# A 32-batch attention and feed-forward kernel: contexts in halves, a mask moved to VectorE, statistics spread out, first stages of a pass reordered

## What was changed

It makes these moves, within a pass unless said otherwise:

- `context(b, g)` becomes two halves of two key blocks each, and halves of the first two contexts alternate with halves of the transposed scores of pairs 4 and 6; ACT's exponentials wait for a half instead of a whole context.
- The third mask of each pair (the last key block) goes from POOL to DVE as a predicated copy of zeros.
- The row sums of the next batch's statistics, in one block after head 10, go one by one behind heads 9 to 12, and the moments behind head 13.
- PE does the second half of the values before the context rows, and the second projection of queries (`project_qk(b, 1, 0)`) and keys (`project_qk(b, 1, 1)`) on either side of `context_transposes`; on ACT and DVE the eviction of those queries (`q_hi`, `q_lo`) comes ahead of that of the transposed contexts (`round_banks`, `rest_of_banks`).
- Heads 8 and 12 are doubled up with heads 7 and 11 between the `up` products; heads 14 and 15 sit between `down` parts, and two `down` parts go between the first transposed scores.
- The high half of the next input (`nT_h`) is copied by DVE instead of ACT; POOL's `norm1` comes after a store instead of before.

```diff
 MAX_AT = 5
-SCORES_AT = ((0, 0), (0, 1), (0, 2), (0, 3))
-STATS_AT = 10
+TWO_AT = (3, 6)
+STATS_FROM = 9
...
+        zeros = v_ones[:, 0, NH * VW:NH * VW + 1].broadcast_to([P, P])
...
@@ -601,9 +603,8 @@
                     apart(pool, "Pool")
                     blocks = probs[:, p % 4, 0:12 * P].rearrange("p (a h q) -> p a h q", h=2, q=P)
                     same, after = blocks[:, :, 0, :], blocks[:, :, 1, :]
-                    last = probs[:, p % 4, 12 * P:14 * P].rearrange("p (a q) -> p a q", q=P)
-                    for part, n, sign in ((same, 6, 1), (last, 2, 1), (after, 6, -1)):
+                    for part, n, sign in ((same, 6, 1), (after, 6, -1)):
                         done = nc.gpsimd.affine_select(
                             out=part, in_=part, compare_op=ALU.is_ge, fill=0.0,
                             base=0 if sign == 1 else WINDOW - P, pattern=[[0, n], [sign, P]],
@@ -623,11 +624,11 @@
                 norm2(c)
                 residual2(c)
                 residuals(b, c, d)
-                if ahead:
-                    norm1(b + 1)
                 next_rows(c)
                 if d is not None:
                     store(d, 1)
+                if ahead:
+                    norm1(b + 1)
                 masks(b)
                 store(c, 0)
             def exps(b, p):
                 for kc in range(NT):
                     until(act, sT_ready, b, NT * p + kc + 1)
-                    if kc == 0 and p >= 4 and p % 2 == 0:
-                        until(act, ctx_ready, b, p // 2 - 1)
+                    if kc % 2 == 0 and p >= 4 and p % 2 == 0:
+                        until(act, ctx_half, b, p - 4 + kc // 2 + 1)
                     n = 4 * P if kc < NT - 1 else 2 * P
                     nc.scalar.activation(probs[:, p % 4, 4 * P * kc:4 * P * kc + n], score_bank[kc][:, 0:n],
                                          ACT.Exp, scale=SCALE).then_inc(exp_done, 1)
@@ -735,10 +736,11 @@
                 if b is not None:
                     values(b, 0)
                     values(b, 1)
+                if b is not None:
+                    q_hi(b, 1)
                 if c is not None:
                     round_banks(c, cT_ready, mix_bank, cn_h, cTh_done)
                 if b is not None:
-                    q_hi(b, 1)
                     k_hi(b, 1)
                 if c is None:
                     act.wait_ge(loaded, 16 * NLOAD)
@@ -757,15 +759,12 @@
                         exps(b, p)
                         if p == 0:
                             max_out(b, 1)
-                        if ahead and p == (NPAIR - 1 if c is None else 1):
-                            round_banks(b + 1, nT_ready, input_bank, nT_h, nTh_done)
                 if ahead:
                     q_hi(b + 1, 0)
                     k_hi(b + 1, 0)
...
-            def stats(b):
-                until(dve, x_loaded, b, 16)
-                for t in range(NT):
-                    nc.vector.bn_stats(stats1[:, t, :], x_in[:, t, :]).then_inc(bn1_step, 1)
+            def row_sums(b, t):
+                if t == 0:
+                    until(dve, x_loaded, b, 16)
+                    apart(dve, "DVE")
+                nc.vector.bn_stats(stats1[:, t, :], x_in[:, t, :]).then_inc(bn1_step, 1)
+            def row_moments(b):
                 for t in range(NT):
                     until(dve, bn1_step, b, t + 1)
                     apart(dve, "DVE")
...
@@ -983,12 +985,25 @@
                     until(dve, ctxq_ready, c, t + 1)
                     heads = score_bank[t][:, :].rearrange("p (h w) -> p h w", w=32)
                     nc.vector.reciprocal(inv_sum[:, t, :].unsqueeze(2), heads[:, :, 0:1]).then_inc(inv_step, 1)
-                for t in range(NT):
-                    heads = score_bank[t][:, :].rearrange("p (h w) -> p h w", w=32)
                     until(dve, inv_step, c, t + 1)
                     nc.vector.tensor_tensor(ctxn[:, t, :].rearrange("p (h d) -> p h d", d=HD), heads[:, :, 1:VW],
                                             inv_sum[:, t, :].unsqueeze(2).broadcast_to([P, NH, HD]), ALU.mult)\
                         .then_inc(ctxn_done, 1)
+            def input_parts(b):
+                for k in range(KD):
+                    until(dve, nT_ready, b, k + 1)
+                    nc.vector.tensor_copy(nT_h[:, k, :], input_bank[k][:, :]).then_inc(nTh_done, 1)
+                rest_of_banks(b, input_bank, nT_h, nTh_done, nT_l, nTl_done)
+            def last_masks(b, p):
+                until(dve, exp_done, b, NT * (p + 1))
+                apart(dve, "DVE")
+                last = probs[:, p % 4, 12 * P:14 * P].rearrange("p (a q) -> p a q", q=P)
+                nc.vector.copy_predicated(last, wraps[:, :].unsqueeze(1).broadcast_to([P, 2, P]),
+                                          zeros[:, :].unsqueeze(1).broadcast_to([P, 2, P])).then_inc(last_ready, 1)
             def q_lo(b, g):
                 until(dve, qkh_done, b, 3 * g + 2)
@@ -1063,7 +1078,7 @@
                                         rest.rearrange("p t d -> p (t d)"), ALU.add).then_inc(y_done, 1)
             def save_ctx(b, g):
-                until(dve, ctx_ready, b, g + 1)
+                until(dve, ctx_half, b, 2 * g + 2)
                 nc.vector.tensor_copy(ctxT[:, g, :], mix_bank[g % 2][:, :]).then_inc(ctx_saved, 1)
             def bias_rows():
@@ -1084,15 +1099,17 @@
                     output_bias()
                 if c is not None:
                     normalise(c)
+                if b is not None:
+                    q_lo(b, 1)
+                if c is not None:
                     rest_of_banks(c, mix_bank, cn_h, cTh_done, cn_l, cTl_done)
                 if b is not None:
-                    q_lo(b, 1)
+                    k_lo(b, 1)
                 if c is not None:
                     after_attention(c, 0)
                     after_attention(c, 1)
                     aggregate2(c)
                 if b is not None:
-                    k_lo(b, 1)
                     for h in range(LOW_AT):
                         head_max(b, h)
                 if c is None:
@@ -1110,37 +1127,48 @@
                             max_split(b, 0)
                             if c is None:
                                 hidden_bias()
-                        if h == STATS_AT and ahead:
-                            stats(b + 1)
+                        if ahead and STATS_FROM <= h < STATS_FROM + NT:
+                            row_sums(b + 1, h - STATS_FROM)
+                        if ahead and h == STATS_FROM + NT:
+                            row_moments(b + 1)
                     max_split(b, 1)
                 if c is None:
                     route_choice()
-                if c is not None:
+                if c is not None and b is None:
                     outputs(c, 0)
-                if b is None:
                     dve.wait_ge(x2_free, LEAD + NB)
                     outputs(c, 1)
                     bias_rows()
                 if b is not None:
+                    last_masks(b, 0)
+                    last_masks(b, 1)
+                    if c is not None:
+                        outputs(c, 0)
                     if ahead and c is not None:
-                        rest_of_banks(b + 1, input_bank, nT_h, nTh_done, nT_l, nTl_done)
+                        input_parts(b + 1)
+                    last_masks(b, 2)
+                    last_masks(b, 3)
                     save_ctx(b, 0)
                     if c is None:
                         route_starts()
+                    last_masks(b, 4)
+                    last_masks(b, 5)
                     save_ctx(b, 1)
                     if c is None:
                         route_slots()
+                    last_masks(b, 6)
+                    last_masks(b, 7)
                     save_ctx(b, 2)
                     if c is None:
                         route_table()
                     if ahead:
                         if c is None:
-                            rest_of_banks(b + 1, input_bank, nT_h, nTh_done, nT_l, nTl_done)
+                            input_parts(b + 1)
                         q_lo(b + 1, 0)
                         k_lo(b + 1, 0)
                     save_ctx(b, 3)
...
@@ -1422,12 +1450,12 @@
                 if t % 2 and part == 3:
                     last.then_inc(down_ready, 1)
-            def scores_T(b, p):
-                if p % 4 == 0:
+            def scores_T(b, p, kcs=range(NT)):
+                if p % 4 == 0 and kcs[0] == 0:
                     until(pe, max_rows[p // 4], b, 32)
-                for kc in range(NT):
+                for kc in kcs:
                     if p == 0:
                         until(pe, max_done, b, NH - 1 + kc // 2)
                     else:
@@ -1438,14 +1466,16 @@
                        k_stack[0:MAX_ROW + 2, p, P * kc:P * kc + P], q_pad[0:MAX_ROW + 2, p, :, P * kc:q1],
                        start=True, stop=True).then_inc(sT_ready, 1)
-            def context(b, g):
```

(109 more changed lines are left out.)

## The program it belongs to

```python
x = x + attn_ref(layernorm(x), ...)          # 32 x 512 x 256
    h = layer_norm(x, ln1_w, ln1_b)
    q, k, v = h @ Wq + bq, h @ Wk + bk, h @ Wv + bv        # 16 heads of 16
    scores = einsum('blhd,bmhd->bhlm', q, k) * scale + bias # row l sees l-128..l
    ctx = einsum('bhlm,bmhd->blhd', softmax(scores), v)
    x = x + ctx @ Wo + bo
    x = x + gelu(layer_norm(x, ln2_w, ln2_b) @ W1 + b1) @ W2 + b2   # 256 -> 1024 -> 256
x = x + ffn_ref(layernorm(x), ...)           # one of 8 matrices (256 x 256) for each position
```

## Baseline

| quantity | value |
|---|---|
| time, median of 3 runs | 2617.17 us (2616.39 to 2618.79) |
| profiled execution: own time / span of the trace | 2612.98 us / 2611.2 us |
| granted TensorE clock, mean of the span | 0.976 |
| busy: PE, weight loads, DVE, ACT, POOL | 2415.5, 1907.4, 1513.2, 1133.8, 1352.9 us |
| PE's share of the chain that ended last | 77% |

### Profiler output for the unedited kernel

One profiled execution on the slowest core, in us unless ns is written; L12 is line 12 of the kernel. 1 busy time (PEld: TensorE's weight loads), 2 busy tenths in 40 slices (PEclk: granted clock), 3 DMA queues, 4 the chain that ended last, 5 costly groups with the idle time before them and its releaser, 6 DMA issues.

```text
span 2611.2 us, 52425 instructions
## 1 busy us (share of the span) xinstructions
PE 2415.5 (93%) x15748; PEld 1907.4 (73%) x15749; DVE 1513.2 (58%) x4324; ACT 1133.8 (43%) x2136; POOL 1352.9 (52%) x1845
## 2 busy tenths in 40 slices
PE   6799999999999999999999999999999999997998
PEld 5577777777777777777777777777777777776776
DVE  5556666655555566665555556666555555653564
ACT  1344433444444444434444444443444444443664
POOL 2355544555545554455554455544555445552676
PEclk7799999999999999999999999999999999998999
DMA  5224444443343344444433434444443434343552
GB/s 153 40 70 87 93 98 97 94 94 88 79 83 76 79 92 98 98 97 94 93 81 76 80 83 85 95 98 97 94 92 83 82 83 83 83 83 118 172 191 104
DMA packets 149707, 245.98 MB, mean 94 GB/s; under 512 B 35234, under 2 KB 90914, under 8 KB 149666
## 3 DMA queue, kind: packets, MB, share of 16 engines
q1 hardware_dynamic: 136996, 211.93, 37.8%
q0 software_dynamic: 12672, 33.58, 3.6%
HBM read 58.72 MB, written 52.43 MB: 43 GB/s over the span
## 4 chain that ended last, share of the span: by engine, by line
PE 77%; issue 8%; ACT 7%; DVE 6%; POOL 2%; DMA 1%; SPq 0%; ACTq 0%; DVEq 0%; POOLq 0%
PE ffn_bank L1277 20%; PE ffn_bank L1420 16%; PE score_bank L1369 9%; PE mix_bank L1453 8%; PE score_bank L1437 8%; ACT probs L723 4%; PE mix_bank L1277 4%; PE score_bank L1277 3%; PE score_bank L1302 2%; PE mix_bank L1327 1%; DVE row_max L1047 1%; PE ffn_bank L1581 1%; POOL out_rows L663 1%; PE mix_bank L1378 1%; PE score_bank L1581 1%
## 5 line engine op out<-in xcount | busy, mean ns | idle before, releaser
L607 POOL TENSOR_SCALAR_AFFINE_SELECT probs<-probs 128x768 f32<-128x768 f32 (+1 forms) x768 | 518.4, 714 | 212.1 <-ACT probs L723 209.9
L723 ACT ACTIVATE probs<-score_bank 128x512 f32<-128x512 f32 (+1 forms) x1024 | 458.6, 548 | 389.9 <-PE score_bank L1437 389.9
L1420 PE MATMUL ffn_bank<-w,hidden 128*128 128x256 f32 x2048 | 492.7, 384 | 0.0
L1041 DVE COPY_PREDICATED score_bank<-wraps,score_bank 128x254 f32<-128x254 uint32 x1024 | 385.7, 422 | 143.4 <-PE score_bank L1369 133.0
L1369 PE MATMUL score_bank<-k_stack,q_pad 96*128 96x256 f32 (+1 forms) x2048 | 362.9, 303 | 69.0 <-DVE row_max L1047 67.2
L1420 PEld LDWEIGHTS ffn_bank<-w,hidden 128*128 128x128 f32 x2048 | 376.9, 193 | 42.5
L1369 PEld LDWEIGHTS score_bank<-k_stack,q_pad 96*128 96x128 f32 x2048 | 310.0, 197 | 130.9 <-DVE row_max L1047 73.9
L1437 PE MATMUL score_bank<-q_pad,k_stack 98*128 98x512 f32 (+1 forms) x1024 | 363.3, 438 | 42.9 <-ACT probs L723 41.9
L1047 DVE TENSOR_REDUCE row_max<-score_bank 128x2 f32<-128x258 f32 x1024 | 386.4, 420 | 0.0
L1437 PEld LDWEIGHTS score_bank<-q_pad,k_stack 98*128 98x128 f32 x1024 | 190.5, 192 | 196.7 <-ACT probs L723 156.8
L709 ACT ACTIVATE hidden<-ffn_bank,b_col 128x512 f32<-128x512 f32 x256 | 176.6, 690 | 316.5 <-PE ffn_bank L1277 316.5
(11 more groups left out here) (196 smaller groups left out, 3840.6 us busy)
## 6 DMA issues: line engine op xcount, KB each, us to landing
q_pad<-q_h SPq DMA_DIRECT2D x512, 128.0 KB, 2.4
k_stack<-k_h SPq DMA_DIRECT2D x512, 64.0 KB, 2.0
q_pad<-q_l SPq DMA_DIRECT2D x256, 128.0 KB, 2.4
attended<-shape_constants SPq DMA_DIRECT2D x32, 544.0 KB, 10.4
x_in<-in_L_attn_x SPq DMA_DIRECT2D x32, 512.0 KB, 4.3
k_stack<-k_l SPq DMA_DIRECT2D x256, 64.0 KB, 2.0
hidden<-attended SPq DMA_DIRECT2D x18, 512.0 KB, 4.0
ctxT<-attended SPq DMA_DIRECT2D x8, 512.0 KB, 4.2
```

The costliest lines, as they stand in the source:

```text
L607: done = nc.gpsimd.affine_select(out=part, in_=part, compare_op=ALU.is_ge, fill=0.0, base=0 if sign == 1 else WINDOW - P, pattern=[[0, n], ...
L723: nc.scalar.activation(probs[:, p % 4, 4 * P * kc:4 * P * kc + n], score_bank[kc][:, 0:n], ACT.Exp, scale=SCALE).then_inc(exp_done, 1)
L1041: nc.vector.copy_predicated(keys[:, :, 0:P - 1], wraps[:, 0:P - 1].unsqueeze(1).broadcast_to([P, 2, P - 1]), keys[:, :, P + 1:2 * P]).then ...
L1420: last = mm(bank[:, D * (t % 2):D * (t % 2) + D], hidden[:, m, P * t:P * t + P], w2[:, m, :], start=m == 0, stop=m == NM - 1)
```

## Timing with the edit

The kernel now needs 4.3% less time.

| quantity | before | changed |
|---|---|---|
| time, median | 2616.78 us (2613.27 to 2618.79) | 2503.86 us (2502.99 to 2505.87) |
| ratio to before | | 0.9571, 95% interval 0.9554 to 0.9588 |
| profiled execution: own time / span | 2612.98 / 2611.2 us | 2502.99 / 2501.2 us |
| granted TensorE clock, mean | 0.976 | 0.980 |
| busy: PE, weight loads (PEld), DVE, ACT, POOL | 2415.5, 1907.4, 1513.2, 1133.8, 1352.9 us | 2355.5, 1868.4, 1684.3, 1111.8, 1315.1 us |

TensorE executes the same 15748 matmuls, and yet the profile counts 60 us less as busy.

The account below looks back on a forecast made before the run. TensorE was taken to bound the loop, busy 67.65 of 71.53 us a pass. Winning 0.76 + 0.9 + 1.3 and losing 1.4 gave about 1.5 us a pass, some 46 us over about 31 passes: 2571 us, range 2532 to 2606.

Parts of the forecast that it names:

- about 3.9 us a pass are waits: Whole pass: TensorE is busy 67.65 of 71.53 us at the full granted clock, leaving about 3.9 us of waits.
- so only these waits can be won: Whole pass: the change leaves TensorE's work alone, so nothing beyond the about 3.9 us of waits can be gained.
- the heads' wait: Row scores: TensorE waits 1.70 us during VectorE's one-block statistics; spreading them should halve this, winning 0.9 us a pass.
- the new wait at the start: Output projection, early in a pass: the reordered evictions make it wait 1.4 us for the contexts' low half.
- The transposed scores, put at 1.3 us a pass: Last stage: waits, the large one 1.05 us for ScalarE's exponentials, should nearly go, winning 1.3 us a pass.
- the first wait: Transposed scores: TensorE's 1.05 us wait for ScalarE's exponentials, to be filled by two down parts.
- The start, 0.76 us won and 1.4 lost: Start of a pass: the 0.76 us wait for evicted values goes, but the output projection waits 1.4 us.
- VectorE ... takes the masks and copies without holding anything up.: Last stage: VectorE, busy only 3.36 us there, takes on masks and copies at no delay.
- The clock, taken as full: Whole pass: TensorE's 67.65 busy us were read as being at the full granted clock.
- The forecast's case for ending slower: Whole kernel: output projection waits about 2.5 us, heads still 1.70, split contexts cost half a microsecond; about 2630 us; slower 0.08.

## Review

### Why the prediction was wrong

The direction was right and the size less than half: 46 us forecast, 112.9 us measured.

**The main cause.** The gain comes above all from two `down` parts (pieces of the feed-forward's second product) that went between the first pairs of transposed scores. Where they now stand TensorE is not the one that sets the pace: ScalarE's exponentials do, and in the changed kernel VectorE's mask copy and output addition behind them. So TensorE's work there costs nothing: with the two parts taken out again the stretch of the transposed scores lasted 17.92 us, the same as with them, and with useless products in their place 17.92 us once more. Moved there alone in the kernel before (which also puts the input's transposes one pair later), the parts took the time from 2615.24 to 2539.49 us, 75.8 us; moved back alone in the changed kernel, they took it from 2503.86 to 2604.59 us. Moved alone they won 2.5 us in a usual pass. The stretch that they left shrank by 1.72 us, which is their own time there, and that of the transposed scores by 0.77. In the latter ScalarE had stood idle for TensorE twice, 0.94 and 0.89 us, and did so only once afterwards, 0.88 us. Which part of the move did this was not isolated: ScalarE's two input copies (1.05 us) also stand one pair later, no longer ahead of the third pair's exponentials, for which TensorE waited 1.05 us. In the changed kernel, moving the parts back cost 1.75 us a pass, and about 1.5 us more in 27 of 30 passes because the granted clock fell.

**The step that failed: "about 3.9 us a pass are waits", "so only these waits can be won".** The forecast took TensorE's busy time, 67.65 us of 71.53, for work that cannot shrink. The changed kernel does the same work in 66.15 busy us, and a pass takes 68.35 us. Gaps between matmuls that wait for the exponentials were counted as busy: the four matmuls of a pair's transposed scores took 1.17 to 1.61 us in the first four pairs before, and take 1.06 to 1.23 us after. Moving the two `down` parts alone accounts for it: over the row scores and the transposed scores TensorE's busy time fell from 52.44 to 50.98 us. The page of before showed it in the weight loads of the transposed scores, which waited 156.8 us for the exponentials where the matmuls showed 41.9 us. With the parts moved, alone or with the rest of the change, the loads wait 82.1 and 83.6 us; with the parts moved back in the changed kernel, 130.7 us.

The waits that do show as idle fell by 1.70 us a pass (3.88 to 2.18), near the 1.5 us forecast. That is in part luck: the heads' wait fell by 1.70 us where 0.9 was forecast, the new wait at the start was 0.92 us instead of 1.4, and another new wait of 0.79 us was put at nothing.

**The transposed scores, put at 1.3 us a pass.** This is the mis-sized term. The mechanism was named, two `down` parts in the first wait, but valued by the bracketed waits alone. Moving the two parts alone measured 2.5 us a pass, of which about 1.0 us were such waits and 1.5 us came off the busy time. The halves of the contexts, named beside it, are worth 0.35 us a pass (undoing them in the changed kernel cost 8 us: 2511.57 us).

**The heads' wait, 1.70 us halved by the spread statistics.** Right in kind and too small: the wait vanished altogether. With the statistics in one block again it was 1.02 us, a pass 0.62 us longer, the time 18 us more (2522.00 us). What took the rest of it was not tried alone.

**The start, 0.76 us won and 1.4 lost.** The new wait came where forecast, in front of the low half of the contexts, with 0.92 us. With the first stages in their old order again a pass is 0.2 us shorter (2497.99 us; the intervals of the two ratios overlap). The net loss of 0.64 us was three times too large. How much of it falls to the order of the evictions is open, as they were put back together.

**"VectorE ... takes the masks and copies without holding anything up."** Not so. The output addition that frees the input's PSUM banks now stands behind the second mask copy, and TensorE waits 0.79 us a pass for it (23.7 us over 30 passes). With the two `down` parts moved in the kernel before, where POOL still does the mask, this wait is absent and the stretch of the transposed scores is 17.48 us long, against 17.92. The masks and copies were not put back alone, so their balance stays open.

**The clock, taken as full.** The pass that was read had a clock of 1.00, but nine of 30 passes had not, and the nine cost 20 us. In the traces the clock falls behind gaps: soon after the heads' wait of 1.71 us, with a mean of 0.53 over 2.60 us, and behind gaps of 0.52 and 0.79 us among the transposed scores, with 0.61 over 4.40 us. The Trainium skill, "TensorE: Matmul & The Clock Gate", section "A second HAM failure mode: psum-queue depth-cycling", tells of another kernel in which small idle times between groups of matmuls made the clock swing between its levels; the trace agrees, by the clocks just given. The same gaps also stand in passes that kept their clock, so they do not settle by themselves in which pass it falls. It took both the moved `down` parts and a shorter heads' wait to end the falls: with the parts moved alone, and a wait of 1.71 us, 13 long passes were left; with no heads' wait but the parts moved back, 27; with the statistics in one block in the changed kernel, and a wait of 1.02 us, none. That filling the gaps keeps the clock up, useful work or not, was shown with the useless products in the parts' place: 46 us faster with more to compute, and no long pass.

**The sum.** The two `down` parts moved alone give 75.8 us. The rest of the change adds 35.6 us (2539.49 to 2503.86): 0.68 us in each of 30 passes, some 20 us; thirteen long passes fewer at 1.63 us, 21 us; less 5 us for a longer first pass (101.2 against 96.2). The forecast's case for ending slower was also added up wrongly: a new wait of 2.5 us, the heads' wait kept and half a microsecond lost on the split contexts come to 0.76 + 1.3 - 2.5 - 0.5, a loss of 0.9 us a pass, or some 2646 us rather than about 2630.

### What to carry to other kernels

Where one engine paces a stretch, work of another engine moved into it is free as long as it fits into that engine's waits there, and it shortens the stretch that it left; ask of each stretch who paces it before adding up waits. Do not take a matmul's busy time for work: read the idle time of its weight loads, and compare the time of one group of matmuls in a stretch that waits with the same group in one that does not. Read several passes of a loop before calling one typical: nine of 30 differed here, by up to 4%.

### What the hardware showed that was not expected

Added matmuls whose results nobody reads made a kernel 46 us faster (2604.59 to 2558.53 us), by filling gaps among the transposed scores (one of them listed with 0.52 us) behind which the granted clock had been falling in 27 of 30 passes, in the one shown to a mean of 0.61 over 4.40 us.

The mask copy on VectorE and the masks on POOL slow each other down. In the changed kernel the copy takes 453 ns in the median and up to 1121, and POOL's larger mask 866 ns in the median and up to 1137, with a mean of 963 (866 before). Of the 317 masks that ran beside a mask copy 222 took over 950 ns, and of the 195 that did not, two did; all 95 copies of over 500 ns ran across two masks. Instructions of the mask copy in the changed kernel (count, then min/median/max ns):

```profile
L1005 DVE COPY_PREDICATED probs<-wraps,v_ones x256: 440/453/1121, 75.3 to 2233.9; 128x256 f32<-128x256 uint32 x128
```

The Trainium skill, "SBUF — State Buffer", section "Who interferes with whom", says that these two engines share a pair of ports, which is an exclusive lock. The longest times, below a copy plus a mask (453 + 866 = 1319 ns), fit that, but no run here took the overlap away, so the mechanism is not shown.
